# Attention and expert block: the relative term of the row maxima taken from the scores' masked operand, by two half-row products

**Profile.** The page is one execution under the profiler, slowest core; times in us unless marked ns, Lnnn a source line. Parts: engine busy times, 40 slices in busy tenths (PEclk is TensorE's granted clock), DMA queues, the critical chain, the costliest instruction groups (busy, mean ns, idle before and its releaser), DMA issues.

```text
span 374.7 us, 8736 instructions
## 1 busy us (share of the span) xinstructions
PE 302.0 (81%) x3300; PEld 191.2 (51%) x3300; DVE 286.2 (76%) x617; ACT 219.0 (58%) x371; POOL 195.8 (52%) x185
## 2 busy tenths in 40 slices
PE   1316579696698688998899799999998999889793
PEld 0114368575586254654565466645664654334341
DVE  3658978968798779898988787888778467776751
ACT  1200047464367268846696399768875896655551
POOL 2249940257503576769345665385347427456462
PEclk9999999999669899999999999999999999999998
DMA  4399035152244127613425066320033232054410
GB/s 98 95 242 311 3 94 125 47 173 56 60 128 127 55 53 187 160 30 45 125 59 165 11 191 149 100 59 1 23 125 96 78 80 62 17 168 102 146 24 29
DMA packets 30730, 36.51 MB, mean 97 GB/s; under 512 B 8152, under 2 KB 20356, under 8 KB 29632
## 3 DMA queue, kind: packets, MB, share of 16 engines
q1 hardware_dynamic: 29264, 35.36, 35.0%
q10 hardware_dynamic: 1424, 0.59, 0.6%
HBM read 31.56 MB, written 4.38 MB: 96 GB/s over the span
## 4 chain that ended last, share of the span: by engine, by line
PE 35%; DVE 27%; DMA 9%; ACT 9%; issue 8%; DVEq 6%; POOL 5%; POOLq 0%; ACTq 0%; SPq 0%
DVE work L758 5%; DVE negmax L696 5%; PE st L818 4%; PE st L827 4%; POOL work L468 3%; PE ot L842 3%; DVE work L751 3%; DVE q_rel L660 3%; DVEq L756 2%; PE rows L799 2%; DMA q_rep<-q_dram 2%; DMA w_s<-comb_dram 2%; DVE q_key L668 2%; DVE x_s L711 2%; PE up_bank L771 2%
## 5 line engine op out<-in xcount | busy, mean ns | idle before, releaser
L468 POOL TENSOR_TENSOR work<-work 128x512 f16<-128x512 f32 x68 | 85.0, 1255 | 102.8 <-ACT work L568 102.7
L453 POOL TENSOR_TENSOR q_rel<-q_rep,qm_s 96x512 f16<-96x512 f16 x64 | 78.8, 1251 | 23.9 <-PE st L827 15.8
L523 ACT ACTIVATE p_s<-st 128x512 f32<-128x512 f32 x96 | 54.4, 597 | 17.0 <-PE st L827 16.0
L758 DVE TENSOR_TENSOR work<-work,w_s 128x512 f32<-128x512 f32 x60 | 56.4, 940 | 7.6 <-DMA w_s<-comb_dram 1.9
L799 PE MATMUL rows<-er_s,q_rel 72*128 72x192 f16 (+11 forms) x198 | 37.4, 236 | 24.6 <-DVE negmax L696 16.8
L696 DVE TENSOR_REDUCE negmax<-rows 128x2 f32<-128x384 f32 (+11 forms) x99 | 43.0, 434 | 15.9 <-PE rows L800 14.6
L568 ACT CAST work<-work 128x512 f16<-128x512 f32 x68 | 41.8, 616 | 22.7 <-DVE work L758 16.3
L751 DVE SCALAR_TENSOR_TENSOR work<-up_bank,b1x_s,work 128x512 f32<-128x512 f32 x55 | 40.9, 744 | 15.6 <-ACT work L560 6.1
L560 ACT ACTIVATE work<-gate_bank,b1g_s 128x512 f32<-128x512 f32 x55 | 37.8, 687 | 21.3 <-PE gate_bank L773 18.4
L818 PE MATMUL st<-q_rel,er_s 100*128 100x64 f16 x768 | 41.5, 199 | 1.2 <-ACT p_s L523 0.9
L827 PE MATMUL st<-q_key,k_key 97*128 97x128 f16 x384 | 40.5, 230 | 1.6 <-DMA q_key<-max_dram 1.5
(11 more groups left out here) (133 smaller groups left out, 622.5 us busy)
## 6 DMA issues: line engine op xcount, KB each, us to landing
w_s<-comb_dram SPq DMA_DIRECT2D x60, 256.0 KB, 3.7
q_rep<-q_dram SPq DMA_DIRECT2D x8, 768.0 KB
work<-in_w1T SPq DMA_DIRECT2D x1, 2176.0 KB, 9.5
q_kb<-q_dram SPq DMA_DIRECT2D x8, 192.0 KB, 3.4
k_key<-k_dram SPq DMA_DIRECT2D x8, 192.0 KB, 3.7
work<-in_w2T SPq DMA_DIRECT2D x1, 1088.0 KB, 5.5
q_dram<-q_h SPq DMA_DIRECT2D x8, 128.0 KB, 1.9
k_dram<-k_h SPq DMA_DIRECT2D x8, 128.0 KB, 2.0
```

The lines of the kernel that those rows point to most:

```text
L453: nc.gpsimd.tensor_tensor(q_rel[0:96, b % 2, 2 * n:2 * n + 2, :].rearrange("p h (n i) -> p h n i", i=QI), q_rep[:, b % 2, 2 * n * S:(2 * n ...
L468: nc.gpsimd.tensor_tensor(act_parts[:, m % LAG, 1, :], act2[:, m % 2, :], act_parts[:, m % LAG, 0, :], ALU.subtract).then_inc(act_split, 1)
L523: nc.scalar.activation(p_s[:, half + kt, m, :], st[n % 2][:, :], ACT.Exp).then_inc(exp_ready, 1)
L758: nc.vector.tensor_tensor(act2[:, m % 2, :], act2[:, m % 2, :], w_s[:, n % WR, :], ALU.mult)\
```

**Timings so far.**

| | before |
|---|---|
| median of 3 runs | 374.63 us |
| the profiled execution | 376.45 us, span 374.7 us |
| TensorE busy | 302.0 us (81%) |
| VectorE busy | 286.2 us (76%) |
| ScalarE busy | 219.0 us (58%) |
| GpSimd busy | 195.8 us (52%) |
| chain that ended last | TensorE 35%, VectorE 27%, DMA 9%, ScalarE 9%, issue 8% |
| mean granted clock of TensorE | 0.974 |

**Reference program.**

```python
QEr  = einsum('bhsd,ld->bhsl', q, Er)
Srel = _skew(QEr)                       # Er row depends on key minus query position
QK   = einsum('bhsd,bhtd->bhst', q, k)
attn = softmax(where(causal, (QK + Srel) / sqrt(dh), -inf))
x = x + tanh(g_xattn) * einsum('bhst,bhtd->bhsd', attn, v)
...
comb = top3(softmax(xt @ gate_w.T))     # 15 routed experts
h = einsum('td,efd->etf', xt, fc1_w) + fc1_b
a = gelu(g) * xh * geglu_mult
y = einsum('etd,te->td', einsum('etf,edf->etd', a, fc2_w) + fc2_b, comb)
x = x + tanh(g_ffn) * (y + shared(xt))
```

**Patch.**

- The 8-query masked operand and its Er table are gone. The relative term of a block of the maxima is now two products, each with the scores' 4-query operand for half of the block, into rows 0 to 63 and 64 to 127 of the same output; the queries within a block are ordered accordingly.
- GpSimd's masking (mask) now works by groups of queries, 8 pieces per batch as before, and row step j waits for piece j/2. The operand has three buffers, so masking waits for the scores of three batches before, not two.
- The key operand is no longer spread by four VectorE products per batch; it is cleared once by GpSimd, and four transfers per batch place its parts (keyq).
- The maxima are stored by two transfers, one per half block.
- The product of the experts' second biases opens the accumulation of a pair, where it closed it before.
- Constants are set at a step of their own, three constant loads are gone, and ORDER is another order of the steps.

```diff
 def row_scores(b, j):
                 if j % 8 == 0:
                     pe.wait_ge(row_ready, 2 * b + j // 8 + 1)
-                    pe.wait_ge(rel8_ready, 2 * b + j // 8 + 1)
+                if j % 2 == 0:
+                    pe.wait_ge(rel_ready, 8 * b + j // 2 + 1)
...
-                    u = S - RI * blk
-                    mm(o, q_rel8[:, p, 128 * blk:128 * blk + 128], er8_s[:, u:u + L], start=(c == 0), stop=False)
-                    ins = mm(o, q_row[:, p, 128 * blk:128 * blk + 128], k_h[:, p, 0:L], start=False, stop=(c == 1))
+                    for g in range(2):
+                        u = S - QI * (2 * blk + g)
+                        mm(o[64 * g:64 * g + 64], q_rel[0:100, b % 3, 2 * blk + g, :], er_s[0:100, u:u + L],
+                           start=(c == 0), stop=False, skip_group_check=True)
+                    ins = mm(o, q_row[:, p, 128 * blk:128 * blk + 128], k_h[:, p, 0:L], start=False, stop=(c == 1),
+                             skip_group_check=True)
 # GpSimd, mask
-                        if b >= 2:
-                            pool.wait_ge(st_done, NTILE * (b - 1))
+                        if b >= 3:
+                            pool.wait_ge(st_done, NTILE * (b - 2))
...
-                        q_rel[0:96, b % 2, 2 * n:2 * n + 2, :].rearrange("p h (n i) -> p h n i", i=QI),
-                        q_rep[:, b % 2, 2 * n * S:(2 * n + 2) * S].rearrange("p (h n i) -> p h n i", h=2, i=QI),
+                        q_rel[0:96, b % 3, 8 * n:8 * n + 8, :].rearrange("p n (h i) -> p n h i", i=QI),
+                        q_rep[:, b % 2, :].rearrange("p (h n i) -> p n h i", h=H, i=QI)[:, 8 * n:8 * n + 8],
 # VectorE
-                if name == "relm":
...
-                if name == "qkey":
...
-                    for c in range(HG):
-                        ins = nc.vector.tensor_scalar(q_key[0:96, b % 2, c * G * S:(c + 1) * G * S], q_kb[:, :],
-                                                      jm_s[:, c:c + 1], None, ALU.mult)
 # transfers
+            def load_key_queries(b):
+                p = b % 2
+                sp.wait_ge(q_stored[p], 32 * (b // 2 + 1))
...
+                if b >= 2:
+                    sp.wait_ge(st_done, NTILE * (b - 1))
+                image = q_dram[p].rearrange("c (r g) s -> (c r) (g s)", g=G)
+                for j in range(HG):
+                    sp.dma_start(q_key[j:96:HG, p, j * G * S:(j + 1) * G * S], image[j::HG]).then_inc(key_loaded[p], 16)
...
-                    sp.dma_start(max_dram[b % 2].rearrange("(h n i) -> n h i", h=H, i=DH),
-                                 max_row[:, :].rearrange("n (h i) -> n h i", h=H)).then_inc(max_stored, 16)
+                    for g in range(2):
+                        sp.dma_start(max_dram[b % 2].rearrange("(h n g i) -> g n h i", h=H, g=2, i=QI)[g],
+                                     max_row[:, 64 * g:64 * g + 64].rearrange("n (h i) -> n h i", h=H))\
+                            .then_inc(max_stored, 16)
 # experts
+                if e == 0:
+                    pe.wait_ge(combT_ready, i + 1)
+                    mm(acc[:, :], b2_s[:, :], combT[:, i % 2, :], start=True, stop=False)
-                if name == "y":
-                    mm(acc[:, :], b2_s[:, :], combT[:, b % 2, :], start=False, stop=True).then_inc(y_done, 1)
```

More of the change, by code:

```diff
@@ L18 @@
 RI = 8
-RW = S + 2 * RI
 UW = 384
@@ L122 @@
-mul:3:10 hi:3:13 lo:3:10 gate:3:15 hi:3:14 down:3:10 up:3:14 wload:3:12 gelu:3:16 wload:3:13 up:3:15 lo:3:11 hi:3:15
-down:3:11 gate:3:16 lo:3:12 up:3:16 lo:3:13 down:3:12 down:3:13 mul:3:11 mul:3:12 mul:3:13 lo:3:14 down:3:14
-down:3:15 down:3:16 hi:3:16 yT:3 mul:3:14 mul:3:15 mul:3:16 lo:3:15 y:3 yback:3 lo:3:16 wload:3:14 out:3
+qstore:0 tr1:0 q:0 kstore:0 ln1:0 stats1:0 rep:0 ql:0 rowm:0:0 ln1:1 mask:0:0 k:0 kl:0 xrest:0 xnT:0 stats1:1
+mask:0:1 memset:0 rowm:0:1 tr1:1 mask:0:2 mask:0:3 vs:0 v:0 ql:1 q:1 qh:0 M:0:0 stats1:2 qstore:1 M:0:1 mask:0:4
@@ new lines @@
+rowm:1:0 kclear:0 mask:0:5 mask:0:6 M:0:2 kh:0 mask:0:7 rowm:1:1 M:0:3 M:0:4 keyk:0 M:0:5 rep:1 M:0:6 xnT:1 M:0:7
+wconst:0 M:0:8 mstore:0 M:0:9 qh:1 mask:1:0 M:0:10 M:0:11 M:0:12 M:0:13 kh:1 k:1 kl:1 mT:0 M:0:14 mask:1:1 M:0:15
+ln1:2 tr1:2 keyq:0 M:1:0 mask:1:2 xnT:2 M:1:1 mask:1:3 mask:1:4 stats1:3 M:1:2 mask:1:5 mask:1:6 mtr:0 M:1:3 M:1:4
+M:1:5 M:1:6 w1prep:0 M:1:7 mload:0 kstore:1 M:1:8 ql:2 qh:2 q:2 ln1:3 w1prep:1 M:1:9 T:0:0 w1prep:2 ctx:0 mask:1:7
+w1prep:3 mask:2:0 T:0:1 M:1:10 T:0:2 M:1:11 stats1:4 w1prep:4 qstore:2 T:0:3 M:1:12 w1prep:5 T:0:4 T:0:5 w1prep:6
@@ new lines @@
+mask:2:1 M:1:13 w1prep:7 T:0:6 kl:2 kh:2 k:2 T:0:7 rowm:2:0 w1prep:8 w1prep:9 T:0:8 mask:2:2 w1prep:10 w1prep:11
+M:1:14 rep:2 w1prep:12 M:1:15 norm:0:1 PV:0:1 otr:0:1 keyk:1 v:1 ln1:4 evac:0:1 vs:1 mask:2:3 mT:1 w1prep:13 mtr:1
+M:2:0 rowm:2:1 T:0:9 kstore:2 T:0:10 tr1:3 xnT:3 T:0:11 qh:3 keyq:1 ql:3 mask:2:4 w1prep:14 q:3 mask:2:5 M:2:1 M:2:2
+w1prep:15 mstore:1 mask:2:6 PV:0:0 evac:0:0 k:3 M:2:3 M:2:4 ctx:1 T:1:0 norm:0:0 ln2:0 w1prep:16 mload:1 otr:0:0
+T:1:1 qstore:3 M:2:5 T:1:2 T:1:3 kh:3 M:2:6 T:1:4 T:1:5 stats2:0 keyk:2 M:2:7 M:2:8 mask:2:7 T:1:6 T:1:7 M:2:9 T:1:8
@@ new lines @@
+M:2:10 kl:3 M:2:11 rowm:3:0 w2prep:0 rowm:3:1 tr2:0 M:2:12 T:1:9 w2prep:1 w2prep:2 PV:1:1 tr1:4 keyq:2 M:2:13
+w2load:0 mask:3:0 otr:1:1 x2l:0 M:2:14 evac:1:1 x2h:0 w2prep:3 rep:3 mask:3:1 M:2:15 norm:1:1 T:1:10 T:1:11 stats1:5
+mstore:2 kstore:3 mtr:2 PV:1:0 w2prep:4 M:3:0 M:3:1 M:3:2 M:3:3 v:2 otr:1:0 vs:2 M:3:4 mT:2 xnT:4 mask:3:2 norm:1:0
+stats2:1 evac:1:0 M:3:5 w2prep:5 M:3:6 w2prep:6 T:2:0 w2prep:7 mask:3:3 T:2:1 mask:3:4 mload:2 qh:4 q:4 T:2:2 M:3:7
+x2l:1 mask:3:5 ln2:1 T:2:3 mask:3:6 keyq:3 M:3:8 ql:4 x2h:1 w2prep:8 logit:0 w2prep:9 tr2:1 T:2:4 T:2:5 w2prep:10
@@ new lines @@
+route:0 lg:0 qstore:4 ctx:2 prob:0 M:3:9 rep:4 T:2:6 T:2:7 M:3:10 T:2:8 PV:2:1 w2prep:11 w2prep:12 evac:2:1 wstore:0
+mask:3:7 T:2:9 mask:4:0 comb:0 wload:0:0 ln2:2 w2prep:13 keyk:3 combT:0 otr:2:1 norm:2:1 w2prep:14 T:2:10 ctx:3
+T:2:11 wload:0:1 wload:0:2 M:3:11 w2prep:15 mstore:3 w2prep:16 k:4 wload:0:3 mask:4:1 rowm:4:0 PV:2:0 M:3:12 up:0:0
+evac:2:0 ln1:5 mload:3 gelu:0:0 gelu:0:1 x2h:2 lo:0:0 otr:2:0 mask:4:2 kh:4 norm:2:0 gelu:0:2 wload:0:4 wload:0:5
+lo:0:1 stats2:2 M:3:13 vs:3 gate:0:0 kstore:4 v:3 mT:3 hi:0:0 M:3:14 gate:0:1 mul:0:0 lo:0:2 gelu:0:3 tr2:2 x2l:2
@@ new lines @@
+M:3:15 gate:0:2 mask:4:3 up:0:1 M:4:0 mtr:3 wload:0:6 mul:0:1 gelu:0:4 hi:0:1 mask:4:4 lo:0:3 kl:4 wload:0:7
+gate:0:3 tr1:5 M:4:1 up:0:2 mul:0:2 gate:0:4 hi:0:2 wload:0:8 down:0:0 T:3:0 qstore:5 gate:0:5 lo:0:4 M:4:2 up:0:3
+keyk:4 xnT:5 M:4:3 T:3:1 wload:0:9 T:3:2 mul:0:3 gelu:0:5 hi:0:3 down:0:1 up:0:4 hi:0:4 mul:0:4 M:4:4 keyq:4 q:5
+up:0:5 gate:0:6 M:4:5 gelu:0:6 qh:5 kstore:5 down:0:2 mul:0:5 gate:0:7 M:4:6 rep:5 gelu:0:7 T:3:3 lo:0:5 rowm:4:1
+rowm:5:0 ln1:6 up:0:6 wload:0:10 hi:0:5 M:4:7 mask:4:5 stats1:6 mask:4:6 mask:4:7 down:0:3 lo:0:6 T:3:4 wload:0:11
@@ new lines @@
+gate:0:8 ql:5 ctx:4 T:3:5 T:3:6 M:4:8 lo:0:7 wload:0:12 T:3:7 kh:5 mul:0:6 mstore:4 kl:5 k:5 M:4:9 mload:4 rowm:5:1
+evac:3:1 PV:3:1 T:3:8 wload:0:13 ln2:3 T:3:9 hi:0:6 keyq:5 otr:3:1 M:4:10 norm:3:1 T:3:10 lo:0:8 mask:5:0 mask:5:1
+T:3:11 up:0:7 mul:0:7 gelu:0:8 evac:3:0 down:0:4 PV:3:0 hi:0:7 gelu:0:9 M:4:11 up:0:8 wload:0:14 lo:0:9 mul:0:8
+norm:3:0 gate:0:9 otr:3:0 M:4:12 gate:0:10 v:4 vs:4 gelu:0:10 up:0:9 lo:0:10 keyk:5 stats2:3 mask:5:2 M:4:13
+down:0:5 lo:0:11 hi:0:8 gelu:0:11 x2h:3 down:0:6 mul:0:9 qstore:6 M:4:14 rep:6 down:0:7 mask:5:3 wstore:1 gate:0:11
@@ new lines @@
+stats1:7 tr2:3 wload:1:0 M:4:15 hi:0:9 up:0:10 gate:0:12 mtr:4 mT:4 gelu:0:12 hi:0:10 x2l:3 down:0:8 mul:0:10 M:5:0
+mask:5:4 lg:1 prob:1 logit:1 lo:0:12 ln1:7 up:0:11 mul:0:11 M:5:1 tr1:6 down:0:9 xnT:6 mul:0:12 gate:0:13 up:0:12
+M:5:2 T:4:0 wload:1:1 T:4:1 down:0:10 mask:5:5 hi:0:11 T:4:2 mask:5:6 M:5:3 gelu:0:13 lo:0:13 qh:6 q:6 up:0:13
+hi:0:12 M:5:4 down:0:11 M:5:5 gelu:0:14 mul:0:13 T:4:3 gate:0:14 wload:1:2 T:4:4 up:0:14 M:5:6 gate:0:15 ql:6
+down:0:12 wload:1:3 M:5:7 mul:0:14 T:4:5 T:4:6 lo:0:14 M:5:8 hi:0:13 route:1 T:4:7 gelu:0:15 lo:0:15 mask:5:7
@@ new lines @@
+evac:4:1 kh:6 hi:0:14 k:6 keyq:6 up:0:15 PV:4:1 mul:0:15 gelu:0:16 gate:0:16 rowm:6:0 kl:6 hi:0:15 down:0:13
+mstore:5 up:0:16 T:4:8 mload:5 mask:6:0 M:5:9 combT:1 mask:6:1 comb:1 gate:1:0 T:4:9 M:5:10 T:4:10 otr:4:1 mul:0:16
+T:4:11 hi:0:16 M:5:11 mask:6:2 gelu:1:0 norm:4:1 down:0:14 up:1:0 M:5:12 wload:1:4 wload:1:5 lo:0:16 PV:4:0 evac:4:0
+mul:1:0 M:5:13 gelu:1:1 norm:4:0 gate:1:1 otr:4:0 down:0:15 stats2:4 gelu:1:2 gate:1:2 M:5:14 wload:1:6 hi:1:0
+hi:1:1 up:1:1 x2h:4 mul:1:1 down:0:16 gelu:1:3 mT:5 vs:5 v:5 gelu:1:4 M:5:15 wload:1:7 gate:1:3 tr2:4 M:6:0 x2l:4
@@ new lines @@
+up:1:2 M:6:1 ln2:4 mul:1:2 mtr:5 mul:1:3 lo:1:0 yT:0 hi:1:2 gelu:1:5 gate:1:4 tr1:7 xnT:7 M:6:2 up:1:3 lo:1:1
+gate:1:5 down:1:0 mask:6:3 lo:1:2 gate:1:6 hi:1:3 ctx:5 mul:1:4 up:1:4 kstore:6 mask:6:4 T:5:0 T:5:1 up:1:5 M:6:3
+down:1:1 gelu:1:6 hi:1:4 rowm:6:1 M:6:4 mul:1:5 wload:1:8 wload:1:9 lo:1:3 lo:1:4 gelu:1:7 down:1:2 T:5:2 M:6:5
```

(149 more changed lines are left out.)

117 lines of the change are left out of this document (10 added, 107 removed).

**Outcome.** Change in run time: +6.1%.

The changed kernel takes 397.48 us (median of 4, 396.43 to 398.95) against 374.01 us for the kernel before (median of 4): 1.061 times as long, 95% interval 1.054 to 1.069. The forecast was 365 us, and faster; it is 23 us slower. Ratios leave out slow runs, of which two of the experiments had many (eight of ten with the halves grouped, four of ten with the content product in halves too), so the median of all ten is given beside the ratio there.

What follows compares the result with a forecast made beforehand. VectorE and TensorE were taken to share the limit where the change acts. Of 18 us on the chain other waits take about half, the opening gives about 3, TensorE takes back about 3: 365 us, range 353 to 377.

Steps and rivals of the forecast that it cites:

- the price of the half-row products: Maxima's relative term on TensorE: one more weight load for each of 256 blocks, 0.02 to 0.05 us each, 5 to 13 us.
- The side-by-side premise: Half-row products write disjoint output halves and run together, as 768 value products of about 273 ns hold TensorE only 24.7 us.
- The worst case that I named: Half-row products run one after the other; TensorE gains over 30 us, half shows, about 383 us; slower by over 1%: 0.11.
- TensorE taking back 3 us of the gain: Added TensorE work, partly in idle time, was to cost about 3 us of the kernel's time.
- The rest of the sum: Gains apart from TensorE's cost: about half of 18 us on the chain that ended last, and about 3 us in the opening.
- 37.8 us of products: VectorE products removed: two per batch for the maxima's relative term, 21.3 us, and four spreading the key operand, 16.5 us.
- 9 from the chain: Removed VectorE products hold some 18 us on the chain that ended last; other waits should take about half.
- 3 from the opening: The kernel's opening, where a memset of 1.76 us sits, was to give about 3 us.
- The wait for GpSimd's masks: Row products now wait for GpSimd's masks, 1.25 us for every two row steps, with GpSimd at 52%.
- The maxima's store: Storing the maxima becomes two stores with smaller pieces; no size in us was given.

**Why the prediction was wrong.**

**The main cause: every change between half-wide and full-wide products costs TensorE about 0.11 us, and the changed kernel makes four of them in each of 128 row steps.** 4 x 128 x 0.11 us is 56 us. TensorE's busy time rose from 302.0 to 354.2 us, and with one full relative product in place of the two halves, which leaves out the second half's own shift of Er, it falls to 298.2 us. That kernel, otherwise the changed one, took 363.4 us against the changed kernel's 397.5. The halves put alone into the kernel before took 406.3 us against 375.1. A row step of 128 keys takes 0.45 us without a change of width, 0.67 with two, whether six or eight products make it up, and 0.90 with four.

**The step that failed** is the price of the half-row products. I took the value products as evidence that narrow products run side by side, which they do, and so counted only one weight load more a block, 0.02 to 0.05 us, 5 to 13 us in all. I named no row for that price; among neighbours of one width the rows bear its size out (two products and their loads take 0.05 us in a block of 16 keys before). The measured term is 0.20 to 0.22 us a block, 52 us of TensorE in all. The value products come 32 or 64 in a row at one width, so their row could not show what a change of width costs; in the changed kernel a full product stands between every two pairs of halves. A narrow load as such is not what cost: with the content product cut into halves too, a block of 128 keys has four narrow loads and takes 0.14 us, against 0.34.

The runs here agree, with 0.11 us a change and nothing like it between halves of the same width. The traces add that the weight load, 0.10 us long, is not started ahead across a change: in the kernel before a content product's load starts a median 0.07 us ahead of it, in the changed kernel never more than 0.01. Whether the 0.11 us are that load, no longer hidden, or the emptying itself, no run here separates.

**The side-by-side premise was right.** From 16 to 256 keys a block grows by 0.20 us with three products and by 0.18 us with two; a second half one after the other would have added some 0.09 us more (half of the 0.18). The worst case that I named, halves that run one after the other (over 30 us of TensorE, 383 us), was right in its direction only: the harm was larger (52 us, 397.5 us) and had another reason. Its cost would have grown with the keys, and the measured one is about the same at 16 and at 256.

**Where it went: onto the path.** I had TensorE taking back 3 us of the gain. TensorE's share of the chain that ended last went from 35% to 62%. Between 40 and 60 us TensorE was busy 14.26 of 20 us and is now busy all 20; from 150 us on it had little room to begin with. Its idle time fell from 72.7 (374.7 - 302.0) to 43.0 us (397.2 - 354.2), so some 30 of the 52 us filled idle time, and the span grew by 22.5.

**The rest of the sum held.** VectorE lost its 37.8 us of products; its total fell by 36.4. With the half products taken out, the remaining change measured 0.968 of the kernel before, about 12 us less; my sum without TensorE's 3 us comes to about 12 (9 from the chain, 3 from the opening). That these two terms are right one by one is not shown, and the new order of the steps is in the 12 too. The wait for GpSimd's masks, which I had weighed, is 2.0 us in all in front of the row products. The maxima's store lands in a median 3.2 us instead of 2.5.

**What to carry to other kernels.**

A narrow product had two prices here: that of its stream, which neighbours of the same width share, and that of the change of width in front of it and behind it. Count the changes in the order in which TensorE gets its products, not the products: grouping the halves of a step, with nothing taken away, was worth 28 us of TensorE time here. And a row of the profile that shows overlap proves it only for the neighbours that it was measured among.

**What was not expected of the hardware.**

- A block of 128 keys cut into four half products (0.14 us) costs almost what two full ones do (0.11 us). "TensorEngine Tiling (Array Packing)" in the Trainium skill says under Restrictions and Gotchas that column tiling turns off the fast weight load; it names no price, in a run of products of one width at most 0.03 us a block shows here, and whether the full products use the fast load no run here tells.
- The 56 us of TensorE time that the changes of width cost can be taken off in two steps of 28 us, and the two were not worth the same. Grouping the half products of a step (326.0 us busy) took the kernel from 397.5 to about 369 us; the full relative product in their place (298.2 us busy) took it to 363.4, only 6 us further. With the median of all ten runs of the first, 375.6 us, the steps are 22 and 12 us. TensorE's share of the chain that ended last was 62%, then 60%, then 41%. What hid the rest of the second saving stays open.
- The mean of VectorE's multiplication by the routing weight went from 940 to 805 ns, and that of GpSimd's mask from 1251 to 1111 ns, with their shapes unchanged (the mask reads and writes in another order). The medians hardly moved (693 and 692 ns, 1038 and 1036 ns): fewer of them ran long, and none ran faster as such. What makes some of them long stays open.
